# Two waits by semaphore taken apart, and the layer norm between attention groups moved behind the next P·V

### What does this kernel compute?

```python
def attn(x, WQ, bQ, WK, bK, WV, bV, proj):          # x (2, 4096, 2048)
    Q = x @ WQ.T + bQ                               # 2048 wide
    K = (x @ WK.T + bK)                             # 512 wide, tiled 4 times
    V = (x @ WV.T + bV)                             # 512 wide, tiled 4 times
    scores = jnp.einsum('btd,bsd->bts', Q, K)       # one head, 2048 wide, causal mask
    attn = jax.nn.softmax(scores, axis=-1) / jnp.sqrt(128)
    return jnp.einsum('bts,bsd->btd', attn, V) @ proj
def ffn(x, ...):                                    # 2048 -> 5632 -> 2048
    hdn = silu((x @ gate_w.T) * gate_s) * ((x @ up_w.T) * up_s)
    return (hdn @ down_w.T) * down_s
x = layernorm(x + attn(x)); x = layernorm(x + ffn(x))
```

### Which lines change?

First, the loads of the K weights and of the V weights get a semaphore each, and the K matmuls wait for the K weights alone. Second, `plan_proj_ln1` is cut in two. The projection with its residual add stays before P·V(g); the norm of both tiles of group g-1, with its two stores, becomes `plan_ln1` and is put after P·V(g), before the scores of g+1. For the last group both parts follow each other.

```diff
                     m_wk = B.dma("gpsimd", lambda e: e.dma_start(out=wk_sb[:], in_=wk_r),
-                                 "swkv")
+                                 "swk")
...
                     m_wv = B.dma("gpsimd", lambda e: e.dma_start(out=wv_sb[:], in_=wv_r),
-                                 "swkv")
-                    mWKV = B.m("swkv")
+                                 "swv")
...
-                            w0 = [(sxc, mx), ("swkv", mWKV), ("se", mk_kfree),
+                            w0 = [(sxc, mx), ("swk", m_wk), ("se", mk_kfree),
                                   ("ve", mv_a0), ("sa0", mA0)]
...
-                            w0 = [(sxc, mx), ("swkv", mWKV), ("ve", max(mk_vfree, mv_a0))]
+                            w0 = [(sxc, mx), ("swv", m_wv), ("ve", max(mk_vfree, mv_a0))]
...
                             pj_free[ps] = B.m("ve")
                             xq_free[ps] = B.m("ve")
                         mv_y1 = B.m("ve")
+                    zT_used = B.m("pe")
+
+                def plan_ln1(g):
+                    for tq in range(2):
+                        q = 2 * g + tq
+                        sx = "sx%d" % tq
                         B.op("vector",
                              (lambda q, tq: lambda e: e.tensor_reduce(
                                  l1s[:, q:q+1], y1s[:, tq, :], axis=AX.X, op=OP.add))(q, tq),
...
                         slot_st[tq] = B.m(sx)
-                    zT_used = B.m("pe")

                 pending = None
                 for g in range(4):
...
                     if pending is not None:
                         plan_proj_ln1(pending)
                     plan_z(g)
+                    if pending is not None:
+                        plan_ln1(pending)
                     pending = g
                 plan_proj_ln1(pending)
+                plan_ln1(pending)
```

### Where does the old version spend its time?

The page is one execution under the profiler, slowest core; times in us unless marked ns, Lnnn a source line. Parts: engine busy times, 40 slices in busy tenths (PEclk is TensorE's granted clock), DMA queues, the critical chain, the costliest instruction groups (busy, mean ns, idle before and its releaser), DMA issues. The chain is left out here.

```text
span 2194.3 us, 19622 instructions; the slowest of 8 cores (2173.0 to 2194.3 us)
## 1 busy us (share of the span) xinstructions
PE 1554.2 (71%) x7922; PEld 782.5 (36%) x7922; DVE 374.6 (17%) x543; ACT 160.0 (7%) x184; POOL 149.8 (7%) x143
## 2 busy tenths in 40 slices
PE   0676559964563563735409999999999959999930
PEld 0222224321121121211104444444444438888830
DVE  0000000001425243242300111111111100000035
ACT  0000000000101001010001001111111100000011
POOL 1000000001000000000001111111111100000000
PEclk9987779985657565565559999999999979999975
DMA  9344563027101204011195887777777695585457
GB/s 119 55 53 62 77 96 62 15 72 120 48 1 48 86 0 134 1 49 47 58 143 58 77 77 76 77 76 76 76 76 75 66 110 81 89 127 82 80 195 276
DMA packets 296223, 175.47 MB, mean 80 GB/s; under 512 B 201690, under 2 KB 283843, under 8 KB 291013
## 3 DMA queue, kind: packets, MB, share of 16 engines
q0 software_dynamic: 258240, 106.97, 42.3%
q1 hardware_dynamic: 37894, 67.24, 9.7%
HBM read 247.60 MB, written 29.36 MB: 126 GB/s over the span
## 5 line engine op out<-in xcount | busy, mean ns | idle before, releaser
L710 PE MATMUL gups<-x1T,gstr 128*128 128x512 bf16 x1408 | 320.4, 381 | 59.2 <-DMA x1T<-x1bd 59.2
L792 PE MATMUL dnps<-dstr,hT 128*128 128x256 bf16 x2816 | 309.1, 273 | 15.9 <-DMA dstr<-dTd 15.9
L720 PE MATMUL gups<-x1T,ustr 128*128 128x512 bf16 x1408 | 318.3, 379 | 0.0
L792 PEld LDWEIGHTS dnps<-dstr,hT 128*128 128x128 bf16 x2816 | 276.2, 98 | 50.1 <-issue 17.4
L710 PEld LDWEIGHTS gups<-x1T,gstr 128*128 128x128 bf16 x1408 | 138.2, 98 | 227.7 <-issue 63.0
L328 PE MATMUL kps<-xch,wk_sb 128*128 128x512 bf16 x512 | 128.4, 408 | 111.8 <-DMA wv_sb<-wvT 65.9
L530 PE MATMUL zpn<-vv,aT_sb 128*128 128x512 bf16 x256 | 129.5, 609 | 109.8 <-DVE aT_sb L523 109.8
L720 PEld LDWEIGHTS gups<-x1T,ustr 128*128 128x128 bf16 x1408 | 137.8, 98 | 166.1
L735 DVE SCALAR_TENSOR_TENSOR hT<-gups,us_col,silu 128x512 bf16<-128x512 f32 x88 | 66.0, 751 | 594.1 <-PE gups L720 594.1
L699 POOL DMA_DIRECT2D gstr<-gTd x44 | 50.3, 1144 | 1096.0 <-DMA x1bd<-y1s 568.3
L348 PE MATMUL vps<-wv_sb,xch 128*128 128x512 bf16 x512 | 116.0, 380 | 0.0
(11 more groups left out here) (97 smaller groups left out, 690.4 us busy)
## 6 DMA issues: line engine op xcount, KB each, us to landing
gstr<-gTd POOLq DMA_DIRECT2D x44, 512.0 KB, 8.0
ustr<-uTd POOLq DMA_DIRECT2D x44, 512.0 KB, 9.8
dstr<-dTd POOLq DMA_DIRECT2D x8, 2816.0 KB, 24.6
xch<-xT POOLq DMA_DIRECT2D x8, 2048.0 KB, 23.6
wq4b<-wq POOLq DMA_DIRECT2D x16, 512.0 KB, 9.1
masks<-msk SPq DMA_DIRECT2D x8, 1024.0 KB, 9.8
Pq<-prj POOLq DMA_DIRECT2D x16, 512.0 KB, 5.4
xqp<-xq SPq DMA_DIRECT2D x32, 256.0 KB, 4.2
```

Source lines behind the costliest of these rows:

```text
L710: (lambda bi, tch, gsl, ct: lambda e: e.matmul(gups[:, gsl, :], gstr[bi][:, ct, :], x1T[:, ct, tch*512:(tch+1)*512], start=(ct == 0), stop ...
L720: (lambda bi, tch, usl, ct: lambda e: e.matmul(gups[:, usl, :], ustr[bi][:, ct, :], x1T[:, ct, tch*512:(tch+1)*512], start=(ct == 0), stop ...
L792: (lambda bi, ts, ps, it: lambda e: e.matmul(dnps[ps][:, 0:256], hT[:, it, ts*128:(ts+1)*128], dstr[bi][:, it, :], start=(it == 0), stop=( ...
```

### How long did it take before?

| | before |
|---|---|
| time, runs | 2195.85 and 2300.26 us (median 2248.06) |
| profiled execution, its time / its span | 2195.88 / 2194.3 us |
| spans of the 8 cores | 2173.0 to 2194.3 us |
| mean granted TensorE clock | 0.82 |
| TensorE busy | 1554.2 us (71%) |
| VectorE busy | 374.6 us (17%) |
| ScalarE busy | 160.0 us (7%) |
| first K matmul starts | 73.48 us |
| TensorE idle before the first gate matmul | 59.2 us |

### What happened to the run time?

Run time stayed within half a per cent, down by 0.45%.

The change made the kernel faster by half a per cent: the ratio to the kernel before is 0.9955, with a 95% interval of 0.9943 to 0.9967. Of 2195.9 us that is 9.9 us (7.2 to 12.5 us). The median is 2188.3 us over 11 runs, against 2199.5 us over 10 of before.

The account below looks back on a forecast made before the run. The prediction took TensorE's wait for weights to bound the start and VectorE to set the pace around the norm. From 2196 us it took 15.5 at the start and added 5 in attention: 2186 us, range 2176 to 2202 us.

Parts of the forecast that it names:

- The start: First chunk: K runs while the V weights load, V pays the slow start; about 15.5 us removed, surviving later loads.
- The norm's place: Attention, VectorE: the norm takes about 9 us a tile wherever it stands, using no idle time under P·V.
- what a large gain would need: P·V: TensorE's clock rising once the gap before it is shorter; the first group's P·V gave no sign of that.
- The gain in the queue of loads: SyncE's queue in attention: second tile's residual loads no longer behind first tile's stores; about 5 us in four groups, -20 us.
- The masks: Before the scores: next group's mask loads stand behind the norm's stores, 10.2 us exposed twice, +20 us.
- The end of attention: Last group: its residual loads stand behind stores in the same way, about +6 us.
- The sum: Whole kernel: 2196 us less 15.5 at the start plus about 5 in attention, about 2186 us.
- the strongest way to the other side: Later weight-sum and chunk loads take back 15 us; masks behind 1.5 MB stores cost nearer 15 us each; about 2206 us.

### Why was the prediction right?

**The main cause.** The kernel became 0.45% faster (9.9 us) because its first K matmuls no longer wait for the V weights, which brought the first V evacuation from 106.5 to 90.5 us. With that half of the change alone the kernel took 0.9898 of before (0.9852 to 0.9945, from two executions). The other half, the layer norm moved behind P·V, gave nothing: alone it took 1.0022 (1.0000 to 1.0044).

**The start, said to give 15.5 us and to keep them.** Right. The prediction let K of the first chunk run in the wait for the V weights. The median core gained 15.9 us by the first V evacuation. K fits into that wait (it is over at 61.3 us, V starts at 71.8), and V pays the slow first matmuls a second time (5.64 us for sixteen instead of 3.63). The argument that chunk loads move along, since each waits for a buffer that TensorE frees, held: from first to last V evacuation it took 341.9 us before and 341.4 after. The Trainium skill, "DMA: Bandwidth & Descriptors", section "Why a DMA increments its semaphore by 16 and not by 1", asks for one semaphore per in-flight slot, because a shared count can pass too early; here the kernel waited for the count of both loads, so the cost was the opposite one: K waited until 73.5 us, where in the kernel after it started at 43.0, as soon as its own weights had landed.

**The norm's place, said to hide nothing.** Right, and this was the reading that counted. VectorE issues in program order, so a norm placed after P·V runs after it and takes the same 9 us a tile; VectorE's many 1.5 us pauses inside P·V stay empty. The kernel with the norm put back before P·V, all else as in the change, was faster, at 0.9856 of before (0.9820 to 0.9892). Nor did TensorE's clock rise in P·V, which the prediction named as what a large gain would need: it was 0.50 before and after.

**The gain in the queue of loads, said to be 5 us in each of four groups.** Right in cause and size. Before, residual loads of the second tile stood in SyncE's queue behind stores that waited for the first tile's norm, and VectorE waited 7 to 8 us for them. With adds of both tiles ahead of both norms the two waits of that pair added up to 2.7 us in the median core. With the norm before P·V, where nothing hides this gain, attention from the second group on took 422.4 us instead of 441.5: 19.1 us for the predicted 20. By stretches it is 4.2, 3.7 and, for the last one with two norms in it, 10.8 us.

**The masks, said to cost 10 us twice.** Right. The prediction said that the mask loads now stand behind the norm's stores. They did so before as well (0.5 us behind the second store's issue, at 727.5 us), but at the start of P·V; now the norm and its stores come after P·V, so the masks were issued at 769.6 us, right when scores wanted them. The two waits add up to 18.0 to 23.3 us over the 8 cores. Against the kernel with the norm before P·V, the two groups took 9.3 and 8.8 us longer (141.2 against 131.9, 141.9 against 133.1). Issuing the masks ahead of the stores removed the waits altogether, so it was the place in the queue that cost the time. It did not win back all of it, since the masks then slowed the last pair of residual loads of a group (waits of 4.8 and 4.5 us instead of 2.8 and 3.1). The Trainium skill, "DMA: Bandwidth & Descriptors", section "Queues, rings and completion order", says that each DMA engine takes descriptors in ring order; the trace agrees, without proving it: the two stores issued just ahead landed 6.2 and 7.4 us after their issue, the masks 12.6 us after theirs.

**The end of attention, said to cost 6 us.** Right: 162.9 us against 157.4 with the norm before P·V, 5.5 us, and the trace has a wait of 7.19 us for the last group's residual behind the stores of the norm before it.

**The sum.** For attention +5 us was predicted, and from the second group on it took 4.2 us longer (441.5 to 445.7), 4.7 us with the move alone. Start and attention give -15.9 + 4.2 = -11.7 us; the median of the 8 spans fell by 11.4 us (2185.1 to 2173.7) and the runs say 9.9. The total of 2186 us came close because it counted both sides of the queue, the loads that no longer stood behind stores and those that newly did, and credited the norm with no overlap. That the terms agree to within 1 us is partly luck, given how much the loads stage varies.

**What was called the strongest way to the other side** was that later loads take back the start's gain. It did not happen, but the stage is the least certain part of the time: from first to last V evacuation the median core took 338.6 to 348.4 us in six executions of six kernels whose code is the same there. That is a spread as large as the whole effect, and only repeated runs see through it.

**What stays open.** Why one profiled execution has a longer loads stage than another was not tried. A kernel that gives VectorE's pauses inside P·V to the norm, in pieces, was not tried either.

### What carries over to other kernels?

When work is moved past another stage, list what each in-order queue issues with it, the DMA-issuing one too: a load that stood behind the moved stores was a prefetch and may now be on the path, here about 10 us for each group's two 1 MB masks. Moving work to a later place on the same in-order engine did not let it run in the pauses of the stage it was moved past; whether cutting it into those pauses would was not tried. And one semaphore for two loads with different first users makes the earlier user wait for both: 16 us here, for an edit of a few lines.

### What did the runs show of the hardware that was not expected?

- Two mask loads of 1 MB, issued right behind a pair of residual loads of 256 KB, stretched VectorE's waits for that pair from about 2.8 to 4.5 and 4.8 us (median core), though the pair was issued first. In the group where no mask follows, the same kernel waited 2.8 us.
- P·V holds a granted clock of 0.50 for its 60 us, with TensorE busy in two thirds of it (38.92 of 58 us); in the scores before it the mean granted clock was 0.76 (651 to 680 us, TensorE busy 18.85 of 29 us, nearly the same share).

The row behind the last figures, from the windows view of the kernel before:

```profile
651.00:680.00 29.00, 18.85 (x74) 7.08 (x74) 15.96 (x20) 3.80 (x2) 0.00 (x0) 0.76 0.00 1
```
